# Slots of the key, query and key-sum steps in a software-pipelined convolution, attention and state-space kernel

## What was changed

VectorE adds the key sums behind the scan of slot 15 and no more behind that of slot 14. It takes the queries of a chunk behind the scan of slot 0 of the next chunk and no more at the end of its own; in the last chunk of an image they are still taken at its end. TensorE makes the keys in slots 1 and 5 (before: 0 and 4), with ScalarE's copy of the transposed input in the same slots and VectorE's copy of the keys in slots 2 and 6 (before: 1 and 5). TensorE's key sums and queries stay in slots 14 and 15. No instruction is added, and none is left out.

```diff
@@ -471,7 +471,7 @@   (TensorE)
-                        if layer0 and n in (0, 4):
+                        if layer0 and n in (1, 5):
                             keys_and_xt(c, (c - par) * 8 + 16, par, n // 4)
@@ -951,13 +951,15 @@   (VectorE)
                         if layer0:
-                            if n in (1, 5):
+                            if n in (2, 6):
                                 take_keys(c, n // 4)
                             if n == 8:
                                 reduce_keys(c)
-                            if n == 14:
+                            if n == 15:
                                 add_sums(c)
-                    if layer0:
+                            if n == 0 and prev:
+                                take_queries(c - 1, w * BODY + j - 1, img * 32 + 48)
+                    if layer0 and not ahead:
                         take_queries(c, w * BODY + j, img * 32 + 48)
```

## The program it belongs to

```python
# layer 0, per image (N = 128*128 tokens)
Q = einsum('oi,bihw->bohw', wq, x_q) + bq          # x_q: convolution, normalization, ReLU
K = einsum('oi,bihw->bohw', wk, x) + bk
Qn, Kn = Q / norm(Q), K / norm(K)
tailor = 1 / (N + einsum('bnm,bm->bn', Qn, Kn.sum(-1) + EPS))
mat = einsum('bmn,bcn->bmc', Kn, V)
out = gamma * (V.sum(-1) + einsum('bnm,bmc->bcn', Qn, mat)) * tailor
# layer 1, 16 states
h = dA_t * h + dBx_t
y_t = h @ C_t
```

## The kernel as it stood

| | |
|---|---|
| measured time | 20399.04 us |
| the profiled execution's own time, its span | 20378.2 us, 20376.4 us |
| TensorE matmuls | 17017.8 us busy (84%) |
| TensorE weight loads | 7152.1 us busy (35%) |
| VectorE | 16607.2 us busy (82%) |
| ScalarE | 11673.1 us busy (57%) |
| GpSimd | 12740.7 us busy (63%) |
| granted TensorE clock, mean | 0.907 |
| chain that ended last | PE 51%, DVE 20%, issue 20%, ACT 4%, DMA 3% |

### Profiler output for the unedited kernel

How to read it: one execution, slowest core, us unless ns; L and a number is a source line. 1 busy time by engine, 2 the same in 40 slices (tenths; PEclk the granted TensorE clock), 3 DMA queues, 4 the chain that set the end, 5 groups by cost and what they waited for, 6 DMA issues and landing times.

```text
span 20376.4 us, 209709 instructions
## 1 busy us (share of the span) xinstructions
PE 17017.8 (84%) x52352; PEld 7152.1 (35%) x52352; DVE 16607.2 (82%) x15366; ACT 11673.1 (57%) x18543; POOL 12740.7 (63%) x5892
## 2 busy tenths in 40 slices
PE   8788888888888888888888888888888888777766
PEld 5333333333333333333333333333333333222222
DVE  0788878888788887888878887888878888899974
ACT  1566656666566665666556665666656666566641
POOL 0566656666566665666666666666666666677740
PEclk8899989999899998999989998999989999899975
DMA  3100010000100001000010001000010000000025
GB/s 114 35 30 30 30 29 30 30 30 30 29 30 30 30 30 29 30 30 30 23 36 30 30 30 29 30 30 30 30 29 30 30 30 27 7 5 5 5 86 198
DMA packets 368334, 717.96 MB, mean 35 GB/s; under 512 B 82829, under 2 KB 83827, under 8 KB 350596
## 3 DMA queue, kind: packets, MB, share of 16 engines
q1 hardware_dynamic: 358852, 647.88, 9.6%
q10 hardware_dynamic: 9216, 67.11, 0.8%
HBM read 562.82 MB, written 152.12 MB: 35 GB/s over the span
## 4 chain that ended last, share of the span: by engine, by line
PE 51%; DVE 20%; issue 20%; ACT 4%; DMA 3%; POOL 1%; DVEq 1%; SPq 0%; ACTq 0%; POOLq 0%
PE banks L441 19%; DVE banks L910 11%; PE banks L354 11%; DVE h_mem L918 5%; PE banks L419 4%; PE banks L427 4%; DMA windows_mem<-g_scr 3%; PE banks L432 2%; PE banks L448 2%; PE banks L413 2%; DVE yt L927 2%; PE banks L349 1%; PE banks L367 1%; PE banks L365 1%; ACT sp_e L647 1%
## 5 line engine op out<-in xcount | busy, mean ns | idle before, releaser
L1046 POOL TENSOR_TENSOR weighted<-h_mem,c_sb 128x1024 f32<-128x1024 f32 x4096 | 9687.5, 2369 | 5927.0 <-PE banks L441 2978.4
L918 DVE TENSOR_TENSOR_SCAN h_mem<-decay_mem,h_mem,banks 128x512 f32<-128x512 f32 x8192 | 10042.3, 1267 | 145.9
L441 PE MATMUL banks<-weighted,ident 128*128 128x512 f32 x16384 | 8248.9, 628 | 218.6 <-DVE yt L927 171.0
L910 DVE TENSOR_TENSOR banks<-u,banks 128x1024 f32<-128x1024 f32 x4096 | 4978.3, 1215 | 1205.6 <-PE banks L427 1156.4
L670 ACT ACTIVATE decay_mem<-dt,A 128x512 f32<-128x512 f32 x8192 | 5402.0, 714 | 58.2 <-POOL dt L1070 58.2
L677 ACT ACTIVATE c_sb<-banks 128x512 f32<-128x512 f32 x4096 | 2437.8, 595 | 5147.0 <-PE banks L432 5133.1
L441 PEld LDWEIGHTS banks<-weighted,ident 128*128 128x128 f32 x16384 | 3255.0, 200 | 3082.2 <-issue 2230.5
L427 PE MATMUL banks<-parts,onehot 96*128 96x512 bf16 x4096 | 1656.9, 405 | 1569.5 <-DVE h_mem L918 1531.2
L354 PE MATMUL banks<-windows_mem,w_taps 128*32 128x512 f32 (+3 forms) x12288 | 2315.0, 577 | 0.0
L427 PEld LDWEIGHTS banks<-parts,onehot 96*128 96x128 bf16 x4096 | 416.7, 102 | 4034.6 <-DVE h_mem L918 2931.8
L419 PE MATMUL banks<-dbl,dt_w 8*128 8x512 f32 x1024 | 890.4, 964 | 933.0 <-DVE parts L896 570.8
(11 more groups left out here) (121 smaller groups left out, 13576.0 us busy)
## 6 DMA issues: line engine op xcount, KB each, us to landing
windows_mem<-in_x SPq DMA_DIRECT2D x256, 1792.0 KB, 7.1
xr_scr<-xr SPq DMA_DIRECT2D x256, 256.0 KB, 2.0
h_mem<-xr_scr SPq DMA_DIRECT2D x64, 1024.0 KB
out<-h_mem ACTq DMA_DIRECT2D x64, 1024.0 KB, 9.4
g_in<-g_tok SPq DMA_DIRECT2D x256, 59.5 KB, 2.6
g_tok<-q_feat SPq DMA_DIRECT2D x8, 1088.0 KB
g_scr<-g SPq DMA_DIRECT2D x256, 34.0 KB
decay_mem<-g_scr SPq DMA_DIRECT2D x32, 136.0 KB
```

The costliest lines, as they stand in the source:

```text
L441: last = nc.tensor.matmul(y_ps[h], ident[:, :], weighted[:, n % WRING, h, :], start=n == 0, stop=n == S - 1)
L910: nc.vector.tensor_tensor(unit_ps[n % 2], u[:, par, :, :], b_ps[n % 2][:, None, :].broadcast_to([128, HALVES, CH]), ALU.mult) \
L918: nc.vector.tensor_tensor_scan(h[:, n, half, :], decay[:, n % DRING, half, :], unit_ps[n % 2][:, half, :], h[:, n, half, CH - 1:CH], ALU.m ...
L1046: nc.gpsimd.tensor_tensor(weighted[:, n % WRING, :, :], h[:, n, :, :], c_sb[:, n % CRING, None, :].broadcast_to([128, HALVES, CH]), ALU.mu ...
```

## A guess before measuring

TensorE was taken to set the pace through the tap slots, with VectorE's slot 14 wait for the key sums on the path. 20399 - 643 - 110 + 67 gave about 19710 us, range 19500 to 19930.

## Timing with the edit

Change in run time: -4.5%.

The kernel after takes 19483.5 us, the median of 4 runs (19479.18 to 19491.17), beside 20399.07 us for the kernel before on the same chip. The ratio is 0.9551, 95% interval 0.9535 to 0.9568: 915.6 us or 4.5% faster. The forecast was 19710 us with a range of 19500 to 19930.

What follows compares the result with a forecast made beforehand.

Steps and rivals of the forecast that it cites:

- The stop for the key sums: Slot 14: VectorE's wait for TensorE's key sums, 2.87 us a chunk, goes whole; 224 x 2.87 = 643 us won.
- The keys of slot 4 ahead of the projection for dt: Slot 4: key products stand in the chain for 0.49 us; moved to slot 5 they fall into TensorE's wait, 110 us won.
- A new wait at the gate of slot 1: Slot 1: VectorE reaches the gate as TensorE finishes the last sums; 0.3 us a chunk allowed, 67 us given back.
- One reading: Chunk's end: queries done at 6012.9, VectorE asks for them about 6014.7, behind the next slot 0, so no new wait.
- 20399 - 643 - 110 + 67: Whole kernel: time before, less key-sum stop and slot 4 keys, plus the gate's wait; about 19710 us.
- from slot 14 to slot 3 VectorE works without a stop: Behind the key-sum wait to slot 3: VectorE never stops, so the wait lies on the path and all 2.87 us go.
- The danger named: Tap slots: the denser stretch lowers TensorE's granted clock, 4 us a chunk lost against 3.1 won, giving 20600 us.

## Afterwards

### Why the prediction was right in direction and too small

The main cause of the measured outcome: VectorE no longer stops in slot 14 for TensorE's key sums. Before, its wait for them was 802.8 us in all, after, 154.4 us, in the stretch ahead of the first image alone. That is 648.4 of the 915.6 us won. Both moves on VectorE are needed for it. With the adding of the sums moved alone, the kernel took 20394 us beside 20413, as VectorE's wait for the queries rose from 74 to 781 us. With the taking of the queries moved alone it took 20548 us beside 20385, and the stop for the key sums stayed (3.08 us a chunk).

The forecast had three terms, and each was met in VectorE's waits.
- The stop for the key sums: forecast 643 us, the wait fell by 648.4 us.
- The keys of slot 4 ahead of the projection for dt: forecast 110 us, the wait for that projection (L891) fell by 110.6 us.
- A new wait at the gate of slot 1, where VectorE takes the last chunk's finished sums: forecast 67 us back, measured 66.3 us.

That the last two agree to a microsecond is luck in part. The 0.3 us of the gate was an allowance, and the 110.6 us hold waits at the images' ends too; within an image the wait of slot 5 fell from 1.87 to 1.38 us, the 0.49 us of the four key products. One reading was off without harm: by its own rows VectorE asks for the queries at about 6014.2 and not 6014.7, still behind their end at 6012.9.

The step that failed is the sum, "20399 - 643 - 110 + 67": it took these for all the terms. It put at nothing what TensorE's clock would give in slots 8 and 9, and it held that from slot 14 to slot 3 VectorE works without a stop, where the rows have a pause. The missing 227 us, 1.0 us a chunk, are three things in the trace, and the rest the mix of slot 5 (0.09 us a chunk) and a stop of 2.94 us and not 2.87 in the chunks counted.
- TensorE's clock entered the forecast only as a risk. In fact the time at 1.2 GHz fell from 8.5 to 7.4 us a chunk, and the mixes of slots 8 and 9, which wait for TensorE behind the products for dt, waited 0.36 and 0.10 us less: 224 x 0.46 = 103 us. The two products for dt took 3.28 us a chunk instead of 3.54. About 0.1 us of this is not the clock but the copy of the keys, which now stands in VectorE's wait of slot 8. With the second pair of keys put back in slot 4, the wait of slot 8 was whole again (1.91 us) and the products took 3.58 us, so with the rest of the change in place this part hangs on the move of the second pair. What shortens the low stretches was not found.
- At every second chunk's end VectorE stood 0.53 to 0.56 us at the turn of its loop, behind the copy of the queries, which were done at 6012.9 where the scans ahead end at 6013.1. 0.25 us a chunk became 0.04: 45 us. The row was there to be read (a pause ahead of the mix of slot 0, though its input had been ready for 4 us), and the forecast left it out. With the taking of the queries moved alone, the pause was gone; that it is the turn of the loop is argued. In the kernel before:

```profile
6013.12 0.23 DVE L836 TENSOR_TENSOR q_feat<-banks,bq_b 128x64 f32 x1
6013.90 1.23 DVE L910 TENSOR_TENSOR banks<-u,banks 128x1024 f32<-128x1024 f32 x1 [0.56 <-PE banks L427]
```

- Small steps that wait break VectorE's stream. Behind a scan that they need not wait for, they start before its end (in the kernel after, the sums are added from 6002.17 on, where the scans from 5999.81 end at 6002.26). With the changes of some hundredths in the remaining waits, 0.25 us a chunk, 56 us, are left for this by subtraction; VectorE's busy time fell by 53.5 us with the same instructions.

What the forecast did not price at all is the first pair of keys, slot 0 to 1. Its term for the gate holds only with the keys gone from slot 0, and that was not said. With all but the second pair as in the kernel after, the time was 19674 us; with both pairs back in slots 0 and 4 it was 19998 us on the same chip. The gate then waited 0.78 instead of 0.36 us a chunk. And the wait for the projection in slot 5 grew from 1.79 to 3.13 us, as the clock fell to 0.5 at the start of slot 4 in 91% of the chunks, and in none with the first pair in slot 1 and all else the same. So the parts do not add: sums and queries alone won 415 us, the keys alone 216 us, both 915 us, some 284 us more than the sum of the parts. By the ratios, VectorE's two moves are worth some 700 us on top of the keys' move, and the keys' move some 500 us on top of theirs.

The danger named, a lower clock in the tap slots that makes the kernel slower, did not come there: TensorE's sums of slots 9 to 13 take 1.9 us before and after. It did come elsewhere. With the taking of the queries moved alone the kernel was 0.8% slower, at 11.7 us of low clock a chunk. In four of the runs the clock was low in slot 4 in 21 to 91% of the chunks, in the kernels before and after in none. What decides that was not found. With sums and queries moved and TensorE's gap of slot 2 filled with idle products it was still so in 70%.

### What to carry to other kernels

Where a bank or a buffer is handed from step to step on two engines, move all steps of the chain or none: with one moved, the stop turned up in full at the next. Price a move of work on the engine that sets the pace by where it lands as well as by its length, and ask at both ends what it stood in front of. Look for pauses with a releaser that had long been done, for they are something else, here most likely the turn of a loop behind a wait.

### What the runs showed of the hardware

- TensorE's clock fell to 0.5 in stretches of some 4, 7 or 10 us, once or twice a chunk, and where they fell moved VectorE's waits by more than 1 us a chunk. With the keys alone moved, its wait in slot 5 was 1.38 us in the chunks with full clock in slot 4 and 2.63 us in those with low clock there; with the sums and queries alone moved, 1.87 and 3.55 us, of which 1.1 us came back in slots 8 and 9. Two kernels whose slot 3 held the same 6.03 us of matmuls in 7.30 us had 0.56 and 1.00 in the 3.9 us behind it. The regular stretch around the products for dt comes after TensorE has waited 1.6 to 2.2 us for VectorE's parts and ends in a dense stretch. By the Trainium skill, TensorE: Matmul & The Clock Gate, Part 1, idleness lowers the clock and activity gives it back; the regular stretch agrees. The stretch in slot 4 is not told by the sum of the gaps ahead of it: the kernel before waits 6.2 us in them in one chunk and is low there in none of 203, the one with sums and queries moved alone waits 4.1 us and is low there in 184. The same section says that the activity is watched in a rhythm of the hardware's own, not of the kernel; whether the position against it decides here, no run shows.
- With a step at the end of its loop's body that could go only 0.2 us ahead of the scans' end, VectorE stood 0.53 to 0.56 us ahead of the next chunk; with nothing to wait for there it did not. The Trainium skill, Vector Engine (DVE) Microarchitecture Reference, section 1.2, has the sequencer issue an instruction's semaphore wait before it reads the opcode. That goes with a stream that cannot run ahead past a waiting step. That the turn of the loop is what is uncovered is argued from the rows, not shown by a run that unrolls the loop.
